# An attention recurrence and two mixtures of experts in one kernel: a location group, encoder sums and half of a shared expert in other places

### What does this kernel compute?

```
def step(carry, tgt):                       # 64 steps, 16 rows, 64 places, state of 64
    s, c, alpha = carry
    f = lax.conv_general_dilated(alpha, conv_w, (1,), 'SAME', ...)      # 10 filters of 101 taps
    e = einsum('a,bta->bt', va, tanh(enc_proj + (s @ Wa_s.T)[:, None, :] + einsum('bft,af->bta', f, Wa_f) + ba))
    e = where(mask, e, -1e30)
    alpha_new = softmax(e, axis=1)[:, None, :]
    g = einsum('bt,btd->bd', alpha_new[:, 0], hbatch)
    y = tanh(g @ L_gy_w.T + L_gy_b + s @ L_sy.T) @ L_yy_w.T + L_yy_b
    rec = tgt @ L_ys.T + s @ L_ss.T + g @ L_gs_w.T + L_gs_b
    ig, fg, cg, og = split(rec, 4, axis=1)
    c_next = sig(fg) * c + sig(ig) * tanh(cg)
    return (sig(og) * tanh(c_next), c_next, alpha_new), y

x = x + tanh(g_xattn[0]) * recurrent(ctx, layernorm(x))          # the loop above, as a scan
x = x + tanh(g_ffn[0])  * mixture0(layernorm(x))     # 16 experts of 256, top 4, one shared expert of 256
x = x + tanh(g_xattn[1]) * attention(layernorm(x), ctx)          # 32 heads on 8, plus mask
x = x + tanh(g_ffn[1])  * mixture1(layernorm(x))     # 16 experts of 128, top 2, a shared expert of 512
```

### What was edited?

In the loop the groups become (0, 8), (8, 22), (22, 32) and the chunks (0, 4), (4, 11), (11, 18), (18, 25), (25, 32). TensorE does the products of the third group at the end of the step before, behind the second, instead of behind the state product. VectorE does the sum of group 1 ahead of the wait for the state product, and the sum of group 2 behind the second addition; the last three additions then have no sum between them.

A mixture gets a number `early` of shared steps that stay in the route: 8 in both, so that nothing moves in the first mixture. In the second, step 8 in the route only finishes step 7; the in-product of step 8 and all that follows run behind the last block, on VectorE in turns with the combine of a tile each. The second half of the shared weights goes into slot 3 too, once block 27 has used it. The gathered rows of the combine lie in `hid` instead of `hidT`, in both mixtures.

```diff
-GROUPS = [(0, 10), (10, 24), (24, 32)]
-
-CHUNKS = [(0, 5), (5, 10), (10, 17), (17, 24), (24, 32)]
+GROUPS = [(0, 8), (8, 22), (22, 32)]
+
+CHUNKS = [(0, 4), (4, 11), (11, 18), (18, 25), (25, 32)]
 WTOP = 8192.0
...
-    def __init__(self, tag, inter, top, shared):
+    def __init__(self, tag, inter, top, shared, early):
         self.tag, self.I, self.K, self.shared = tag, inter, top, shared
+        self.early = early
         self.IC = inter // P
...
-MOES = [Moe("f0", 256, 4, 1), Moe("f1", 128, 2, 2)]
+MOES = [Moe("f0", 256, 4, 1, NT), Moe("f1", 128, 2, 2, NT)]
 NEG = -1e30
...
         NYG = 6
-        yrow = [hidT[:, i // 2, (i % 2) * H:(i % 2 + 1) * H] for i in range(NYG)]
+        yrow = [hid[:, i, :] for i in range(NYG)]
         NBM = MOES[0].NB
...
-                for h in range(mo.shared):
-                    if m == 0:
-                        sp.wait_ge(s["yg_mm"], 1)
-                    else:
-                        sp.wait_ge(s["attb_mm"], NT)
-                    w = 4 - mo.shared + h
-                    sp.dma_start(wbuf1[w][:, :, :], a[f"s1_{m}"][h]).then_inc(q("sw_in"), 16)
-                    sp.dma_start(wbuf2[w][:, :, :], a[f"s2_{m}"][h]).then_inc(q("sw_in"), 16)
+                def shared_weights(h):
+                    sp.dma_start(wbuf1[3][:, :, :], a[f"s1_{m}"][h]).then_inc(q("sw_in"), 16)
+                    sp.dma_start(wbuf2[3][:, :, :], a[f"s2_{m}"][h]).then_inc(q("sw_in"), 16)
+
+                if m == 0:
+                    sp.wait_ge(s["yg_mm"], 1)
+                else:
+                    sp.wait_ge(s["attb_mm"], NT)
+                shared_weights(0)
                 for i in range(NT):
...
                         sp.wait_ge(q("hot_mm"), NT * mo.K)
-                    if c_ == 2 and mo.shared == 2:
-                        sp.wait_ge(q("sh_o"), NT * mo.shared)
                     weights(Turn(0, c_))
-                if mo.shared == 1:
-                    sp.wait_ge(q("sh_o"), NT * mo.shared)
+                sp.wait_ge(q("sh_o"), mo.early)
                 step(Turn(0, 0))
...
                 for n in range(mo.NB - 6, mo.NB):
+                    if n == mo.NB - 3 and mo.early < NT * mo.shared:
+                        sp.wait_ge(q("o_mm"), mo.NB + 1)
+                        shared_weights(mo.early // NT)
                     step(Turn(0, n), more=n + 3 < mo.NB)
...
-                    v.wait_ge(s["sw_rdy"], l + 1)
-                    noted()
-                    add_state(0)
-                    add_state(1)
                     v.wait_ge(s["loc_b"], l + 1)
                     note(encoder_location(1))
+                    v.wait_ge(s["sw_rdy"], l + 1)
+                    noted(1)
+                    add_state(0)
                     noted()
-                    add_state(2)
+                    add_state(1)
                     v.wait_ge(s["loc_c"], l + 1)
                     note(encoder_location(2))
+                    add_state(2)
+                    noted()
                     add_state(3)
-                    noted()
                     add_state(4)
...
-            def shared_step(m, n):
+            def shared_step(m, n, late=False):
...
                 p_, o_ = n % 2, (n - 1) % 2
-                if n > 0:
+                if n > 0 and not (n == mo.early and late):
                     v.wait_ge(q("sh_zt"), n)
                     v.tensor_copy(zT[o_][:, :, :], bank[2][:, 0:256].rearrange("p (c t) -> p c t", c=2)).then_inc(q("sh_ztr"), 1)
-                if n < NT * mo.shared:
+                if n < NT * mo.shared and not (n == mo.early and not late):
                     v.wait_ge(q("sh_th"), n + 1)
...
                     v.tensor_tensor(zb[p_][:, :], ga[p_][:, :], bank[p_][:, 256:512], ALU.mult).then_inc(q("sh_z"), 1)
-                if n > 0:
+                if n > 0 and not (n == mo.early and late):
                     i = (n - 1) % NT
...
                                        ALU.add).then_inc(q("list_rdy"), 1)
-                for n in range(8, NT * mo.shared + 1):
-                    shared_step(m, n)
+                shared_step(m, 8)
...
                 q = lambda n: s[f"{mo.tag}_{n}"]
-                v.wait_ge(q("sh_x"), NT * mo.shared)
+                late = mo.early < NT * mo.shared
+                if late:
+                    shared_step(m, mo.early, True)
                 for n in range(NT * mo.K):
                     i, k = n // mo.K, n % mo.K
+                    if k == 0:
+                        if late:
+                            shared_step(m, mo.early + i + 1, True)
+                        v.wait_ge(q("sh_x"), NT * mo.shared - NT + i + 1)
                     v.wait_ge(q(f"yg_in{n % NYG}"), 16 * (n // NYG + 1))
...
                     c.activation(sc[:, :, :], sc2[:, :, :], ACT.Exp).then_inc(q("act_done"), 1)
-                for n in range(NT * mo.shared):
-                    c.wait_ge(q("sh_mm"), n + 1)
-                    if n >= 2:
-                        c.wait_ge(q("sh_z"), n - 1)
-                    c.activation(gth[n % 2][:, :], bank[n % 2][:, 0:256], ACT.Tanh, scale=0.5).then_inc(q("sh_th"), 1)
+                def shared_gates(ns):
+                    for n in ns:
+                        c.wait_ge(q("sh_mm"), n + 1)
+                        if n >= 2:
+                            c.wait_ge(q("sh_z"), n - 1)
+                        c.activation(gth[n % 2][:, :], bank[n % 2][:, 0:256], ACT.Tanh, scale=0.5).then_inc(q("sh_th"), 1)
+
+                shared_gates(range(mo.early))
...
                 out_(Turn(0, mo.NB - 1))
+                shared_gates(range(mo.early, NT * mo.shared))
...
-            U0 = 8
+            U0 = GROUPS[0][1]
             (_, U1), (_, U2) = GROUPS[:2]
...
             locations(range(U1, U2)).then_inc(s["loc_b"], 1)
+            locations(range(U2, NU)).then_inc(s["loc_c"], 1)
             with t.Fori(0, L // 2) as l2:
...
                     ins.then_inc(s["sw_rdy"], 1)
-                    locations(range(U2, NU)).then_inc(s["loc_c"], 1)
                     t.matmul(EB[0:B, 0:T], ident[0:B, 0:B], maskb[:, :], start=True, stop=False)
...
                     ins.then_inc(s["gt_rdy"], 1)
-                    locations(range(0, U0), hi=False)
-                    locations(range(U0, U1)).then_inc(s["loc_a"], 1)
+                    locations(range(0, U0), hi=False).then_inc(s["loc_a"], 1)
                     locations(range(U1, U2)).then_inc(s["loc_b"], 1)
+                    locations(range(U2, NU)).then_inc(s["loc_c"], 1)
...
                     h, i, p_ = n // NT, n % NT, n % 2
-                    t.wait_ge(q("sw_in"), 32 * mo.shared)
+                    t.wait_ge(q("sw_in"), 32 * (h + 1))
                     if n >= 2:
...
                     for c in range(HC):
-                        ins = t.matmul(bank[p_][:, :], hidT[:, c, i * P:(i + 1) * P], wbuf1[4 - mo.shared + h][:, c, :], start=(c == 0),
+                        ins = t.matmul(bank[p_][:, :], hidT[:, c, i * P:(i + 1) * P], wbuf1[3][:, c, :], start=(c == 0),
                                        stop=(c == HC - 1))
...
                     for c in range(2):
-                        ins = t.matmul(bank[3 + n % 2][:, :], zT[n % 2][:, c, :], wbuf2[4 - mo.shared + n // NT][:, c, :], start=(c == 0),
+                        ins = t.matmul(bank[3 + n % 2][:, :], zT[n % 2][:, c, :], wbuf2[3][:, c, :], start=(c == 0),
                                        stop=(c == 1))
...
-                def sh_step(n):
-
-                    if n >= 1:
+                def sh_step(n, late=False):
+
+                    if n >= 1 and not (n == mo.early and late):
                         sh_turn(n - 1)
-                    if n < NT * mo.shared:
+                    if n < NT * mo.shared and not (n == mo.early and not late):
                         sh_in(n)
-                    if n >= 1:
+                    if n >= 1 and not (n == mo.early and late):
                         sh_out(n - 1)
...
                              stop=(n == NK - 1)).then_inc(q("hot_mm"), 1)
-                for n in range(8, NT * mo.shared + 1):
-                    sh_step(n)
+                sh_step(8)
...
                 outer(Turn(0, NB - 1))
+                if mo.early < NT * mo.shared:
+                    for n in range(mo.early, NT * mo.shared + 1):
+                        sh_step(n, True)
```

### Where does the old version spend its time?

How to read it: one execution, slowest core, us unless ns; L and a number is a source line. 1 busy time by engine, 2 the same in 40 slices (tenths; PEclk the granted TensorE clock), 3 DMA queues, 4 the chain that set the end, 5 groups by cost and what they waited for, 6 DMA issues and landing times.

```text
span 1447.1 us, 37047 instructions
## 1 busy us (share of the span) xinstructions
PE 1109.5 (77%) x14135; PEld 734.9 (51%) x14135; DVE 647.7 (45%) x2253; ACT 372.7 (26%) x1198; POOL 223.8 (15%) x423
## 2 busy tenths in 40 slices
PE   3877777777777777878799999993177778988880
PEld 2566666667666666633344445441033334446560
DVE  5554455555554555347322222223668756422223
ACT  2222222222222222110122222220077710013330
POOL 0000000000000000004111111114622201012214
PEclk7755555555555555579999999997589979999995
DMA  7000000000000000111499999994400030139986
GB/s 204 6 0 0 0 0 0 0 0 0 0 0 0 0 0 0 44 59 44 167 338 357 354 367 361 336 367 135 132 1 0 0 145 23 36 110 332 321 286 191
DMA packets 63857, 170.67 MB, mean 118 GB/s; under 512 B 7957, under 2 KB 24213, under 8 KB 57174
## 3 DMA queue, kind: packets, MB, share of 16 engines
q1 hardware_dynamic: 53750, 137.30, 26.4%
q0 software_dynamic: 10080, 33.04, 7.9%
HBM read 143.54 MB, written 26.77 MB: 118 GB/s over the span
## 4 chain that ended last, share of the span: by engine, by line
PE 51%; DVE 23%; DMA 8%; ACT 7%; issue 6%; POOL 4%; SPq 2%; DVEq 0%; POOLq 0%; ACTq 0%
PE bank L1219 12%; PE bank L1088 6%; PE bank L1233 6%; DMA region<-in_w 5%; PE bank L1159 4%; PE bank L1109 4%; DVE encloc L487 3%; PE bank L1176 3%; DVE pact L508 3%; POOL hidT L840 3%; PE bank L1099 2%; PE bank L1065 2%; ACT prob L913 2%; ACT pact L981 2%; PE bank L1212 1%
## 5 line engine op out<-in xcount | busy, mean ns | idle before, releaser
L1219 PE MATMUL bank<-region,work 128*128 128x512 f32 (+1 forms) x624 | 234.1, 519 | 19.7 <-DMA region<-in_w 18.5
L1219 PEld LDWEIGHTS bank<-region,work 128*128 128x128 f32 x624 | 114.3, 193 | 99.1 <-issue 82.9
L694 DVE SCALAR_TENSOR_TENSOR ga<-gth,bank 128x256 f32<-128x256 f32 (+1 forms) x78 | 28.7, 368 | 255.7 <-ACT gth L951 255.7
L1088 PE MATMUL bank<-va,th 128*16 128x2 f32 x4096 | 133.7, 167 | 9.6 <-ACT th L911 0.2
L1088 PEld LDWEIGHTS bank<-va,th 128*16 128x16 f32 x4096 | 122.6, 103 | 30.9 <-ACT th L911 30.9
L1065 PE MATMUL bank<-al,region 128*128 128x16 f16 x2072 | 123.0, 175 | 19.9 <-DVE al L534 19.0
L833 POOL DMA_INDIRECT work<-hid_d,tli x78 | 74.3, 953 | 381.5 <-PE bank L1212 348.9
L1065 PEld LDWEIGHTS bank<-al,region 128*128 128x128 f16 x2072 | 108.2, 104 | 29.1 <-DVE al L534 27.4
L1233 PE MATMUL bank<-region,zT 128*128 128x512 f32 x250 | 121.0, 596 | 0.9 <-DVE zT L701 0.9
L1067 PE MATMUL bank<-al,region 128*128 128x16 f16 x2072 | 114.0, 174 | 0.0
L911 ACT ACTIVATE th<-pact 128x80 f32<-128x80 f32 (+2 forms) x320 | 79.0, 284 | 126.6 <-DVE pact L508 117.5
(11 more groups left out here) (223 smaller groups left out, 1677.0 us busy)
## 6 DMA issues: line engine op xcount, KB each, us to landing
region<-in_w SPq DMA_DIRECT2D x47, 1024.0 KB, 6.8
region<-in_w SPq DMA_DIRECT2D x78, 512.0 KB, 7.9
y_d<-work SPq DMA_DIRECT2D x78, 256.0 KB, 5.4
region<-in_w SPq DMA_DIRECT2D x31, 256.0 KB, 6.2
hid_d<-hid SPq DMA_DIRECT2D x16, 256.0 KB, 3.8
region<-in_s SPq DMA_DIRECT2D x3, 1024.0 KB, 4.9
xres<-in_x SPq DMA_DIRECT2D x8, 256.0 KB, 4.4
region<-comb_d SPq DMA_DIRECT2D x2, 1024.0 KB, 10.3
```

The costliest lines, as they stand in the source:

```text
L1088: ins = t.matmul(EB[0:B, 2 * u:2 * u + 2], th[:, u * B:(u + 1) * B], va2[:, :], start=False, stop=(u == NU - 1))
L1219: ins = t.matmul(bank[2 + b.par][:, 0:2 * I], xgT[b.par][:, c, :], wbuf1[b.slot][:, c, 0:2 * I], start=(c == 0), stop=(c == HC - 1))
```

### What were the times without the change?

| | |
|---|---|
| runs | 1455.30, 1444.97, 1449.51 us |
| median | 1449.51 us |
| profiled execution | 1448.91 us |
| its span | 1447.1 us |
| mean granted TensorE clock, as a share of 2.4 GHz | 0.750 |
| busy, share of the span | TensorE 77%, VectorE 45%, ScalarE 26%, GpSimd 15% |
| the chain that ended last, by engine | TensorE 51%, VectorE 23%, DMA 8%, ScalarE 7%, issue 6%, GpSimd 4%, SP's queue 2% |

### Faster or slower?

Change in run time: -2.6%.

| | before | after |
|---|---|---|
| median | 1448.13 us (4 runs, 1444.97 to 1455.30) | 1410.55 us (4 runs, 1409.20 to 1414.45) |
| ratio, 95% interval | | 0.9738 (0.9696 to 0.9780) |
| span of the profiled execution | 1447.1 us | 1409.5 us |
| mean granted TensorE clock | 0.750 | 0.761 |

The changed kernel is 2.6% faster; 1411 us was forecast. Its lines stand a little further down: the state's last operation is L556, the energy products L1099, the encoder sums L489.

What follows compares the result with a forecast made beforehand. No engine bounds the whole: the loop is a serial ring, transfers bind the second mixture's blocks, and gathers, sums and stores end it. Span 1447.1 - 19.2 - 19.5 = 1408.4, median 1411 us, 8 in 10 for 1400 to 1431.

Steps and rivals of the forecast that it cites:

- The loop, 19.2 forecast: Loop of 64 steps: 0.21 us a step from earlier energy products plus 0.09 from `la`; bounds 6 and 24 us.
- The first step of the argument: Loop, VectorE: the third addition stands behind the 0.44 us sum of group 1, which could run in the idle gap.
- an ordinary step: Loop step without the branch: energy products end earlier, a gain of 0.28 us.
- one with the branch: Every second loop step: branch on VectorE delays the sum by 0.22 us, middle of its bounds, leaving a gain of 0.14.
- The gain of `la`: Loop: `la` follows `tg` instead of the sum of group 0, 0.09 us a step, bounds 0.00 and 0.09.
- Which frees nothing: Loop, TensorE: taking the 16 products from behind the state product gains nothing, since the energy products waited for tanh.
- Rival A: Loop, VectorE: a sum holds the engine to its row's end, so the loop gains nothing; time 1430, chance 0.12.
- The mixture, 19.5 forecast: Second mixture: eight shared steps moved behind the blocks end the kernel 19.5 us earlier, bounds 15 and 22.
- The front: Second mixture: first turn of a block at 1245.0 instead of 1284.81, 39.8 us earlier, bounds 39.0 and 41.3.
- the late weights: Second mixture: 1.5 MB of shared weights loaded on SP behind block 27's store, charged 0.5 us, bounds 0 and 2.
- rival C: Late shared steps: TensorE's clock falls to 1.2 GHz, 5.37 us more each, 1454 us with all eight; chance 0.04.

Runs made afterwards that it cites:

- sum1_only: Kernel before with only the sum of group 1 moved ahead of the wait for the state product; 1431.11 us, ratio 0.9869.
- add2_first: Changed kernel with the third addition ahead of the sum of group 2; 1406.09 us, ratio 0.9708 to the kernel before.
- third_back: Changed kernel with the third group's products put back behind the state product; 1413.25 us, ratio 0.9746 to the kernel before.
- mix_only: Kernel before with the mixture's edits alone; 1431.04 us, ratio 0.9865.
- old_groups: Changed kernel with the groups of before (10, 14 and 8 units); 1413.49 us, ratio 0.9748 to the kernel before.
- branch_hidden: Changed kernel with the next step's sum of group 1 issued at the step's end, ahead of the loop's branch; 1406.20 us, ratio 0.9706 to the kernel before.
- loop_best: Changed kernel with add2_first and branch_hidden joined and chunks of 4, 7, 9, 6 and 7 units; 1401.16 us, ratio 0.9652 to the kernel before.
- loop_only: Kernel before with the loop's edits alone (groups, chunks, third group's place, VectorE's order); 1430.37 us, ratio 0.9867.
- tail_order: Changed kernel with the second mixture's last zT copy and last gather sums earlier on VectorE; 1406.26 us, ratio 0.9707 to the kernel before.
- both_best: Changed kernel with loop_best and tail_order together; 1394.44 us, ratio 0.9619 to the kernel before.

### Why the prediction held, and where its terms were off

**The loop, 19.2 forecast, 20.1 measured.** The first step of the argument, that the third addition stood behind a sum that could run in the gap, is shown by sum1_only. Reading each step from the end of the state product to VectorE's maximum over the energies, an ordinary step gains 0.294 us (0.28 forecast) and one with the branch 0.147 (0.14). The branch had no row and was taken as the middle of its bounds, 0.22 us; the rows give 0.20, and that closeness is luck. The gain of `la` is 0.10, forecast 0.09. What the forecast did not see is what was left. Its working has the third chunk's products wait for the third tanh (304.92), and does not say that this wait, 0.08 us in each step, is there only because the sum of group 2 stands ahead of the third addition (add2_first).

**"Which frees nothing" failed.** The prediction said so of the products behind the state product. With the order of before the timeline bears it out: the products ended at 295.40 and the sum of group 2 started at 296.08; with the new order they are in that sum's way, and their going is worth 3.9 us (third_back). The total did not suffer, because the step's working had the sum start without a wait.

**Rival A.** A sum that held VectorE to the end of its row would have left the loop at 537 us. An addition that starts 0.37 us into a sum of 0.45 shows otherwise, and sum1_only's 18.7 us with it. The Trainium skill, "VectorE: DVE Perf Modes", section "The DRAIN you can't avoid", says that the next operation does not start until the pipe empties, and adds that one that is not held starts earlier. The prediction took the first sentence alone for rival A's rule; these rows go with the second.

**The mixture, 19.5 forecast: 15.6 in this trace, 19.6 by the ratio of mix_only.** The front came out as worked (39.6 against 39.8). In this trace three terms of the sum are off: the late weights, charged at 0.5 us, were waited for for 1.27; the last out-product ran at half clock, 3.68 for 1.98 us; the blocks took 1.6 us more, for which the sum had nothing. Together 0.8 + 1.7 + 1.6 = 4.1 against the 3.9 that are missing. Of rival C only the 1.7 us of the last out-product came about.

None of the three is a fixed price of the change. Six more traces have the same mixture: mix_only, third_back, old_groups, add2_first, branch_hidden and loop_best. In them the late weights are waited for for 0 to 1.17 us, the blocks take 128.7 to 131.9 us (129.2 in the kernel before and in loop_only, 134.2 in sum1_only, all three with the old mixture), and the last out-product takes 1.98 to 3.48 us, always behind a wait of 2.60. In branch_hidden it runs at full clock:

```profile
1394.60 1.98 PE L1189 MATMUL bank<-region,zT 128*128 128x512 f32 x4 [2.60 <-DVE zT L581]
```

Front, blocks and tail together take 186.5 to 191.5 us in the seven traces, and 207.0 in the trace of before: 15.5 to 20.5 us less. The 19.5 lies inside. TensorE's clock was 0.50 from 1223.6 to 1230.4, in the first block, behind a wait of 3.03 us; that this made the blocks longer is not shown.

**The total is better than its parts, and that is in part luck.** In this trace the route of the second mixture and the stages before it gave 3.5 us that no term has, the start took 1.6, and the loop gave 0.9 more; with the mixture's 3.9 less that leaves 1.1 us. The span was forecast at 1408.4 and measured at 1409.5. The 3.5 us are not shown to be the change's: from the loop's last row to the first gather of the second mixture's blocks it is 638.4 us before and 634.9 after, but 638.9 in loop_best with all of the change, and 634.9 in loop_only. Misses of both signs met in one execution. What the runs do bear out are the parts by themselves: 19.3 us for loop_only where the loop was forecast at 19.2, and 19.6 for mix_only where the mixture was forecast at 19.5, each to some 3 us.

### What carries over to other kernels?

In a serial ring, look for an operation that an idle engine could have done before its wait ended, and check what the moved operation itself waits for: its producer may have to move too, as the third group's did for the sum of group 2 and group 1's did not. Work that is moved behind the last stage is paid back mostly as far as it covers what stood open there, and the order of the last few operations then decides some microseconds. A loop's branch costs nothing where an issued operation still runs, and 0.15 us a turn here where it did not.

### What did the runs show of the hardware?

The loop's branch holds up VectorE's next operation by 0.20 us (sum started 0.40 against 0.20 us behind the start of the operation ahead), and nothing of it is left when a sum of 0.45 us is issued just ahead of it. An addition that follows a sum starts 0.08 us before the sum's row ends (304.62 against 304.70), although it waits on a semaphore for the state product. At the end of the changed kernel TensorE's granted clock was 0.50 from 1401.1 to 1404.5, where the engine had waited 2.60 us just before, and the out-product took 3.68 us. Behind the same wait it took 1.98 us in branch_hidden and 1.99 in loop_best, as at 2.4 GHz, so the wait by itself does not decide it; with a wait of 0.52 us in its place it took 1.98 in both kernels that have it (tail_order, both_best).
